# Two-layer edge-conditioned GNN: in layer 0 ScalarE issues the loads and message stores and SyncE only the stores of the sums; in layer 1 the copy of the message sums comes first in a step; two boundary tables are loaded inside the loop

### What does this kernel compute?

```python
def _L0_gnn_ref(x, edge_index, edge_attr, W1, b1, W2, b2, root, bias, ln_w, ln_b):
    src, dst = edge_index
    h = jax.nn.silu(edge_attr @ W1 + b1)
    We = (h @ W2 + b2).reshape(-1, IN_C, OUT_C)
    msg = jnp.einsum('ei,eio->eo', x[src], We)
    summed = jax.ops.segment_sum(msg, dst, num_segments=N_NODES)
    cnt = jax.ops.segment_sum(jnp.ones_like(dst, dtype=x.dtype), dst, num_segments=N_NODES)
    out = summed / jnp.maximum(cnt, 1.0)[:, None] + x @ root + bias
    return jax.nn.silu(_layernorm(out, ln_w, ln_b) + x)

def _L1_gnn_ref(feat, efeat, W_msg, b_msg, W_attn, b_attn, src, dst):
    w_m = (efeat @ W_msg + b_msg).reshape(E, in_f, -1)
    w_a = (efeat @ W_attn + b_attn).reshape(E, in_f, -1)
    h_src = feat[src][:, :, None]
    e1, e2 = w_m * h_src, w_a * h_src
    seg_max = jax.ops.segment_max(e2, dst, num_segments=N)
    ex = jnp.exp(e2 - seg_max[dst])
    attn = ex / jax.ops.segment_sum(ex, dst, num_segments=N)[dst]
    return jax.ops.segment_sum(e1 * attn, dst, num_segments=N).sum(axis=1)

h = jnp.maximum(_layernorm(x, axis=-1), 0.0)
x = x + _L0_gnn_ref(h, edge_index, edge_attr_8, ...)
h = jnp.maximum(_layernorm(x, axis=-1), 0.0)
x = x + _L1_gnn_ref(h, edge_attr_16, ..., src, dst)
```

### What does the change do?

In layer 0 SyncE keeps only the sum stores in its loop. ScalarE issues, at the start of its chunk and before it copies the transposed rows, the message store of the chunk before, the edge load, and by turns the load of the node rows and of the attributes to be split, or the load of source indices. In layer 1 ScalarE's copy of the message sums goes from fourth place to first in its step. At step 188 of 196 SyncE loads six of the seven groups of the first two boundary tables, into a part of the buffer that nothing else uses then; the seventh group and the other two tables are loaded after the loop as before. In the tail, the first two blocks' sums are placed one after each half of the boundary work instead of both after the two halves.

```diff
+EARLY = 2
+ASIDE = 8 * (STEPS // 8 - 1) + 4
 
 
...
-        top1, place[0] = place[0] - 2 * CT * C, base1
-        rows4 = [carve(EP, EG * W).rearrange("p (g w) -> p g w", g=EG) for _ in range(4)]
+        top1 = place[0] - 2 * CT * C
+        rows4 = [carve(EP, EG * W).rearrange("p (g w) -> p g w", g=EG) for _ in range(EARLY)]
+        place[0] = base1
+        rows4 += [carve(EP, EG * W).rearrange("p (g w) -> p g w", g=EG) for _ in range(4 - EARLY)]
         place[0] = base1 + 10 * ENDS
...
+        def load_pair(eng, i, q):
+
+            g = 2 * i + q
+            if later(i, g - 1):
+                eng.wait_ge(l0_hx, g - 1)
+            n = chunks_of(i, q)
+            for b in range(n):
+                eng.dma_start(xin[q][:, b, CT:, :].rearrange("p (j t) c -> p j (t c)", j=2),
+                             x_blk[:, bass.ds(4 * g + 2 * b, 2), :]).then_inc(l0_x[q], 16)
+
+        def load_src(eng, i, q):
+
+            g = 2 * i + q
+            if later(i, g - 1):
+                eng.wait_ge(l0_c, g - 1)
+            eng.dma_start(src0[q], src_cols[:, bass.ds(2 * g * CT, 2 * CT)]).then_inc(l0_src[q], 16)
+
+        def load_edges(eng, i, q, b):
+
+            c = 4 * i + 2 * q + b
+            if later(i, c - 1):
+                eng.wait_ge(l0_z, c - 1)
+            eng.dma_start(ea8[b][0:K8, :], ea8T[:, bass.ds(c * CE, CE)]).then_inc(l0_in[b], 16)
+
+        def load_split(eng, i, q):
+
+            g, cols = 2 * i + q, split_cols(i, q)
+            if later(i, g):
+                eng.wait_ge(sp_r, 2 * g - 1)
+            eng.dma_start(spx[:, 0:cols], ea16T.rearrange("c (b n) -> (c b) n", b=8)[:, bass.ds(g * SPLITC, cols)]
+                         ).then_inc(sp_in, 16)
+
+        def keep_msg(eng, i, q, b):
+
+            c = 4 * i + 2 * q + b
+            eng.wait_ge(l0_msg, c + 1)
+            eng.dma_start(msg_tab[bass.ds(c * CT, CT), :, :].rearrange("t p c -> p t c"), msg[b]
+                         ).then_inc(l0_kept[b], 16)
+
+        def after(i, q, b, n):
+
+            k = 2 * q + b + n
+            return i + k // 4, k // 2 % 2, k % 2
+
...
-            def chunk(i, q, b, last=False):
-                first = isinstance(i, int) and 4 * i + 2 * q + b == 0
-                full = not isinstance(i, int)
-                if b == 1:
-                    p = after(i, q, 0, 6)
-                    if full or 2 * p[0] + p[1] < PAIRS:
-                        load_src(p[0], p[1])
-                if b == 0:
-                    p = after(i, q, 0, 4)
-                    if full or 2 * p[0] + p[1] < PAIRS:
-                        load_pair(p[0], p[1])
-                    if not first:
-                        load_split(i, q)
-                a = after(i, q, b, 2)
-                if full or 4 * a[0] + 2 * a[1] + a[2] < NCH:
-                    load_edges(*a)
-                if not first:
+            def chunk(i, q, b):
+                if not (isinstance(i, int) and 4 * i + 2 * q + b == 0):
                     for part in range(3):
                         put(*before(i, q, b), part)
-                keep_msg(i, q, b)
-
-            load_src(0, 0)
+
+            load_src(sp, 0, 0)
             sp.wait_ge(s_rows, 1)
-            load_pair(0, 0)
-            load_edges(0, 0, 0)
+            load_pair(sp, 0, 0)
+            load_edges(sp, 0, 0, 0)
...
-            load_src(1, 0)
-            chunk(0, 0, 0)
             sp.wait_ge(s_row, 1)
             sp.wait_ge(s_zeroed, 64)
             for c in range(1, 4):
...
+            def ends_of(m, lo_, hi_):
+                return row_tab[m, :, :, :].rearrange("t q w -> (t q) w").rearrange("(g p) w -> p g w", p=EP)[:, lo_:hi_, :]
+
             def slot(i, k):
 
+                if isinstance(i, int) and 8 * i + k == ASIDE:
+                    for q in range(2):
+                        sp.wait_ge(l1_rowd[q], 16 * (ASIDE - 2))
+                    for m in range(min(EARLY, 2)):
+                        sp.dma_start(rows4[m][:, 0:EG - 1, :], ends_of(m, 0, EG - 1)).then_inc(b_early, 16)
+                    if EARLY > 2:
+                        for q in range(2):
+                            sp.wait_ge(l1_rowl[q], 8 * (ASIDE - 4))
+                        sp.dma_start(rows4[2][:, 0:EG - 1, :], ends_of(2, 0, EG - 1)).then_inc(b_early, 16)
                 if valid(i, k - 6):
                     n, q = 8 * i + k - 6, k % 2
                     sp.wait_ge(l1_ac, n + 1)
...
                 sp.wait_ge(l1_rowa[q], 8 * STEPS)
             sp.wait_ge(l1_F, STEPS)
             for m in range(4):
-                sp.dma_start(rows4[m], row_tab[m, :, :, :].rearrange("t q w -> (t q) w")
-                             .rearrange("(g p) w -> p g w", p=EP)).then_inc(b_in, 16)
+                first = EG - 1 if m < EARLY else 0
+                sp.dma_start(rows4[m][:, first:, :], ends_of(m, first, EG)).then_inc(b_in, 16)
 
 
...
                 c = 4 * i + 2 * q + b
                 g = 2 * i + q
                 first = isinstance(c, int) and c == 0
+                full = not isinstance(i, int)
                 if first:
                     act.wait_ge(first_hx, 1)
                 else:
                     act.wait_ge(l0_hx, g + 1)
+                    keep_msg(act, *((i, q, 0) if b else (i, 0, 1) if q else (i - 1, 1, 1)))
+                a = after(i, q, b, 2)
+                if full or 4 * a[0] + 2 * a[1] + a[2] < NCH:
+                    load_edges(act, *a)
+                if not full and c == 1:
+                    load_src(act, 1, 0)
+                    load_pair(act, 1, 0)
+                elif b == 0 and not first:
+                    p = after(i, q, 0, 4)
+                    if full or 2 * p[0] + p[1] < PAIRS:
+                        load_pair(act, p[0], p[1])
+                    load_split(act, i, q)
+                if not full and c == 2:
+                    load_src(act, 1, 1)
+                elif b == 1 and (full or c > 1):
+                    p = after(i, q, 0, 6)
+                    if full or 2 * p[0] + p[1] < PAIRS:
+                        load_src(act, p[0], p[1])
                 act.wait_ge(l0_ht, c + 1)
                 wait_pos(act, l0_root, c)
                 nc.scalar.activation(hT, bank[4][:, 0:256].rearrange("p (g e) -> p g e", g=2), ACT.Copy
...
                     chunk(i, c // 2, c % 2)
             for c in range(4 * (PAIRS // 2 - 1), NCH):
                 chunk(c // 4, c // 2 % 2, c % 2, last=(c == NCH - 1))
+            keep_msg(act, PAIRS // 2, 0, 0)
             for k in range(1, 3):
                 cast(PAIRS // 2, 0, k)
 
...
             rows_rstd(0, 0)
 
             def slot(i, k):
+                if valid(i, k - 6):
+                    n, q = 8 * i + k - 6, (k - 6) % 2
+                    act.wait_ge(l1_F, n + 1)
+                    wait_pos(act, l1_rowa[q], 8 * (n - (k - 6) % 2))
+                    wait_pos(act, l1_Fc, n - 1)
+                    nc.scalar.activation(asum[q], bank[6][0:P, :], ACT.Copy).then_inc(l1_ac, 1)
                 if valid(i, k - 2):
                     n, q = 8 * i + k - 2, k % 2
                     act.wait_ge(l1_MT, n + 1)
...
                     nc.scalar.activation(lnd[q], both(bank[5][0:P, :]), ACT.Ln).then_inc(l1_ln, 1)
                     act.wait_ge(l1_ln, n + 1)
                     nc.scalar.activation(both(bank[5][0:P, :]), lnd[q], ACT.Exp, scale=-1.0).then_inc(l1_R, 1)
-                if valid(i, k - 6):
-                    n, q = 8 * i + k - 6, (k - 6) % 2
-                    act.wait_ge(l1_F, n + 1)
-                    wait_pos(act, l1_rowa[q], 8 * (n - (k - 6) % 2))
-                    wait_pos(act, l1_Fc, n - 1)
-                    nc.scalar.activation(asum[q], bank[6][0:P, :], ACT.Copy).then_inc(l1_ac, 1)
                 if valid(i, k - 1):
                     n, b, s, q = 8 * i + k - 1, ((k - 1) % 8) // 4, (k - 1) % 4, (k - 1) % 2
                     act.wait_ge(l1_apart, n + 1)
...
                     rows_rstd(i, k // 4 + 1)
 
             run_slots(act, slot)
+            act.wait_ge(b_early, 16 * EARLY)
             act.wait_ge(b_in, 64)
             nc.scalar.activation(rows4[2], rows4[2], ACT.Exp).then_inc(b_row, 1)
             for j in range(12):
...
                 cols = 4 * EP if r == 0 else ENDS - 4 * EP
                 nc.scalar.activation(bound1[:, m, h, r * 4 * EP:r * 4 * EP + cols], bank[j % 8][:, 0:cols],
                                      ACT.Copy).then_inc(b_Tc, 1)
-            act.wait_ge(b_d, 1)
+            act.wait_ge(b_d, 2)
             nc.scalar.activation(bm_c[:, :, :], bm_c[:, :, :], ACT.Exp).then_inc(b_x, 1)
             nc.scalar.activation(bm_w[:, :, :], bm_w[:, :, :], ACT.Exp).then_inc(b_x, 1)
             for h in range(2):
...
             rows_relu(0, 0, m)
             run_slots(dve, slot, ch, LINKS1)
 
-            dve.wait_ge(b_in, 64)
-            V.tensor_tensor(rows4[0], rows4[0], rows4[1], ALU.subtract).then_inc(b_row, 1)
-
             V.tensor_scalar(bm_nf, live_e[:, :], 2.0, -1.0, ALU.mult, ALU.add)
```

(52 more changed lines are left out.)

### What did one profiled run look like?

One profiled execution on the slowest core, in us unless ns is written; L12 is line 12 of the kernel. 1 busy time (PEld: TensorE's weight loads), 2 busy tenths in 40 slices (PEclk: granted clock), 3 DMA queues, 4 the chain that ended last, 5 costly groups with the idle time before them and its releaser, 6 DMA issues.

```text
span 2041.1 us, 39180 instructions
## 1 busy us (share of the span) xinstructions
PE 1545.3 (76%) x7464; PEld 1125.2 (55%) x7464; DVE 1705.2 (84%) x3488; ACT 1326.3 (65%) x3142; POOL 1178.1 (58%) x1196
## 2 busy tenths in 40 slices
PE   4587777777777569648888888888888888888711
PEld 2355454544545365226666666666666666667511
DVE  7888888788879579549999999999999999999752
ACT  1355444454445554139888898998889898989720
POOL 6666666656654000046777777777777777777431
PEclk7799999899899789769999999999999999999955
DMA  6633333333333433422222232222223222222155
GB/s 199 188 77 78 78 78 77 77 69 78 78 77 82 128 101 95 127 72 82 57 60 77 57 82 57 74 65 61 79 58 82 58 77 63 62 78 59 32 160 157
DMA packets 287692, 173.26 MB, mean 85 GB/s; under 512 B 103634, under 2 KB 269424, under 8 KB 287500
## 3 DMA queue, kind: packets, MB, share of 16 engines
q1 hardware_dynamic: 233892, 150.79, 26.0%
q0 software_dynamic: 38240, 9.70, 4.5%
q10 hardware_dynamic: 15466, 11.86, 1.8%
HBM read 104.79 MB, written 68.28 MB: 85 GB/s over the span
## 4 chain that ended last, share of the span: by engine, by line
PE 39%; issue 15%; ACT 15%; SPq 12%; DVE 11%; DMA 7%; POOL 1%; ACTq 1%; DVEq 0%; POOLq 0%
PE psum L1012 10%; PE psum L990 8%; ACT arena L1224 6%; ACT arena L1232 5%; SPq L504 5%; PE psum L970 4%; PE psum L958 4%; PE psum L981 4%; SPq L505 4%; DMA out_dram<-arena 2%; DMA msg_tab<-arena 2%; PE psum L821 2%; DVE arena L1500 1%; PE psum L841 1%; DVE arena L1548 1%
## 5 line engine op out<-in xcount | busy, mean ns | idle before, releaser
L766 POOL DMA_INDIRECT arena<-x_tab,arena x392 | 372.9, 951 | 349.1 <-DMA arena<-in_src_cols_dram 220.2
L735 POOL DMA_INDIRECT arena<-in_x_dram,arena x392 | 403.3, 1029 | 240.2 <-issue 126.0
L776 POOL DMA_INDIRECT ft_tab<-arena x392 | 384.3, 980 | 143.1 <-issue 116.7
L1881 DVE TENSOR_TENSOR arena<-psum,arena 128x512 f32<-128x512 f32 x392 | 268.8, 686 | 63.6 <-PE psum L958 51.8
L1012 PE MATMUL psum<-arena 128*128 128x256 f32 x784 | 217.4, 400 | 121.3 <-ACT arena L1232 121.2
L821 PE MATMUL psum<-w_sb,arena 128*128 128x256 f32 x784 | 217.5, 412 | 70.6 <-DVE arena L1500 67.1
L1906 DVE TENSOR_TENSOR_SCAN arena<-arena,psum 128x256 f32<-128x256 f32 x392 | 246.2, 670 | 0.8 <-PE psum L981 0.8
L1012 PEld LDWEIGHTS psum<-arena 128*128 128x128 f32 x784 | 133.4, 189 | 204.8 <-issue 162.8
L1001 PE MATMUL psum<-arena 128*128 128x256 f32 x784 | 223.1, 387 | 2.3 <-ACT arena L1219 2.3
L990 PE MATMUL psum<-arena 128*128 128x256 f32 x784 | 201.8, 380 | 0.1
L821 PEld LDWEIGHTS psum<-w_sb,arena 128*128 128x128 f32 x784 | 143.9, 199 | 101.9 <-DVE arena L1500 77.4
(11 more groups left out here) (219 smaller groups left out, 3385.6 us busy)
## 6 DMA issues: line engine op xcount, KB each, us to landing
agg_tab<-arena SPq DMA_DIRECT2D x392, 68.0 KB
arena<-flag_tab SPq DMA_DIRECT2D x49, 512.0 KB
arena<-dst_tab SPq DMA_DIRECT2D x49, 512.0 KB
row_tab<-arena SPq DMA_DIRECT2D x784, 4.0 KB
agg_tab<-arena SPq DMA_DIRECT2D x4, 1666.0 KB, 13.1
arena<-agg_tab SPq DMA_DIRECT2D x8, 816.0 KB, 4.9
arena<-in_x_dram SPq DMA_DIRECT2D x50, 128.0 KB, 4.2
arena<-in_x_dram,arena POOLq DMA_INDIRECT x392, 4.4
```

The costliest lines, as they stand in the source:

```text
L735: pool.indirect_dma_start(out=xin[q][:, b, t, :], out_offset=None, in_=x, in_offset=bass.IndirectOffsetOnAxis(ap=src0[q][:, b * CT + t:b * ...
L766: pool.indirect_dma_start(out=rows1[b][:, t, :], out_offset=None, in_=x1_tab, in_offset=bass.IndirectOffsetOnAxis(ap=src1[b][:, t:t + 1], ...
L776: pool.indirect_dma_start(out=ft_tab, out_offset=bass.IndirectOffsetOnAxis(ap=sc1[b][:, t:t + 1], axis=0), in_=fts[b][:, t, :], in_offset= ...
L1881: V.tensor_tensor(En[k % 8][:, t, :, :].rearrange("p m (o i) -> p m o i", i=C), bank[t][0:P, :].rearrange("p (m o i) -> p m o i", m=2, i=C ...
```

### What were the times without the change?

| | |
|---|---|
| median of 3 runs | 2042.4 us (2038.2 to 2046.61) |
| the profiled execution's own time | 2043.32 us |
| its span | 2041.1 us |
| granted TensorE clock, mean | 0.919 |
| busy: DVE | 1705.2 us (84%) |
| busy: PE | 1545.3 us (76%) |
| busy: ACT | 1326.3 us (65%) |
| busy: POOL | 1178.1 us (58%) |

### What was predicted before the run?

SyncE's queue was taken to bound layer 0, and a cycle between TensorE and ScalarE layer 1, with VectorE's work next. Gains of 65 + 50 + 9 = 124 us gave 2042 - 124 = 1918 us, range 1880 to 1970 us.

### What happened to the run time?

New time over old: 0.954, so faster.

The changed kernel takes 1947.06 us (median; 1944.26 to 1951.26) where the kernel before takes 2040.3 us in the same runs: a ratio of 0.954, with a 95% interval of 0.951 to 0.957, or 93 us less. The forecast was 1918 us with a range of 1880 to 1970 us.

A forecast was written before the change was run, and what follows sets the result against it.

The forecast's parts named there:

- SyncE sets layer 0's pace: Layer 0: sum-store trains start 13.2 us apart, the first takes 9.1 us; moving issues spares SyncE some 10 us a chunk.
- its strongest rival: Layer 0: only the message store's place behind the train cost time; moving it ahead gives 2000 us or less.
- The pace passes to VectorE at no charge for ScalarE's issues: Layer 0: VectorE, busy 565 of 700 us, becomes the bound; ScalarE's issues fall mostly where it waits for TensorE.
- my 65 us: Layer 0's gain: 52 us of VectorE's message wait plus some 13 us for loads issued earlier.
- the mechanism: Layer 1: copy first fills ScalarE's 96.7 us wait and ends TensorE's 121.2 us wait for the copy.
- the term: Layer 1: a gain of 50 us, of at most 76 us that VectorE's work leaves.
- The tail: Tail: about half the boundary tables loaded early gives 7 us, an earlier first block sum 2 us.
- The strongest way to a loss: Layer 0: ScalarE's issues delay hidden values and one-hots, 2.5 us over 49 chunks, 122 us back; about 2090 us.

### Why was the prediction right in its direction and range, and too large in its gain?

The main cause of the 93 us: in layer 0 SyncE, which does no arithmetic, set the pace of the kernel before, and the change took enough from it that VectorE sets the pace now. A turn of four chunks went from about 53.6 to 47.8 us. When SyncE was given four loads a chunk that nothing reads, with addresses and waits that follow the loop's counter, while all real loads stayed on ScalarE, a turn took about 53.2 us again and the kernel 1997.2 us: 50 us were lost, the whole gain of layer 0 (47.7 us by the two traces). Layer 1's new order gave 37 us and the tail 8 us.

**SyncE sets layer 0's pace: right, but its stop at the loop's turn was overlooked.** I read it from two trains of eight sum stores that start 13.2 us apart and take 9.1 us. The step held against its strongest rival: with the message store put ahead of the train and still on SyncE, the kernel took 2040.8 us, no change at all, although VectorE's wait named that store; and with only the loads moved it took 1944.4 us, the whole gain. What I overlooked is the loop's turn. Once in four chunks 3.1 to 3.3 us passed between two of SyncE's issues, most of it right after its branch, and 50 instruction packets moved in 522 us, against 6 in 464 us in the changed kernel. By these lengths the stop was over half of the 5.8 us by which a turn got shorter; that is an estimate, since no run takes the stop away alone. Four added loads of fixed address brought neither back: SyncE then needed 47 us a turn and the kernel took 1950.8 us, so the number of issues alone was not the bound. The loads with register work brought both, and the old pace. The page "Runtime: NRT & Kernel Launch" of the Trainium skill says in its section on instruction fetch that a taken branch whose target is outside the window of held instructions stalls the engine until a DMA has fetched it. The packets and the gap at the branch agree with that. The gap stood in the two loops whose turn has 293 and 300 of SyncE's instructions in the trace, and in none of those with 286 or fewer. That the length brings it on fits but is not shown by itself.

**The pace passes to VectorE at no charge for ScalarE's issues: the step that failed.** I counted 65 us for layer 0, 52 us for VectorE's wait for the message store and 13 us for loads issued earlier, and it gave 48 us. Neither part named the cause: with the store put ahead of the train nothing was gained, and with all loads on ScalarE but SyncE loaded again nothing of the gain was left. Two things were left out besides. The first is at the start. ScalarE clears a large table with four stores in the third chunk, and the moved issues now stand in its queue right behind them:

```profile
68.32 7.80 ACTq L448 DMA_DIRECT2D ft_tab<-arena  x4
76.22 4.15 ACTq L506 DMA_DIRECT2D msg_tab<-arena  x1
80.41 5.02 ACTq L492 DMA_DIRECT2D arena<-in_ea8T_dram  x1
85.47 2.31 ACTq L477 DMA_DIRECT2D arena<-in_x_dram  x2
87.81 0.55 ACTq L499 DMA_DIRECT2D arena<-in_ea16T_dram  x1
88.41 0.44 ACTq L485 DMA_DIRECT2D arena<-in_src_cols_dram  x1
88.95 0.38 ACT L1108 ACTIVATE arena<-psum 128x256 f32<-128x256 f32 x1 [27.10 <-issue]
```

Issues that take 0.4 to 0.5 us each later take 4.15 and 5.02 us here, ScalarE does no arithmetic for 27 us (17 us at this place before), and VectorE waits 8.4 us at once. VectorE spreads each chunk's messages in one operation; from the second chunk's to the fifth's it took 65.8 us, where it took 59.3 us before. With the message store back on SyncE this wait was 4.3 us and this stretch 61.9 us, and the last sum store came 4 us earlier. The second is a limit that SyncE had hidden: ScalarE's squares, which stand behind its one-hots, now end last in every second chunk, and VectorE waited 36 us for them. With the squares put ahead of the one-hots the kernel took 1926.2 us, 21 us less, which is more than the 17 us that were missing in layer 0; so my 65 us were no measure of what VectorE could gain. This wait is not the price of the moved issues. In the chunks that end with squares they do fall where ScalarE waits for TensorE, as I had read it; in the others they put off ScalarE's copy of the transposed rows, by about 1.4 us a chunk (30.8 us in 21 chunks from 130 to 600 us), but VectorE's waits for TensorE come to only 3 us from 110 to 600 us. From the hidden values to the squares ScalarE takes 5.16 us in both kernels (505.77 to 510.93 us before, 405.53 to 410.69 us after). It is that VectorE's chunk got shorter and ScalarE's chain did not.

**Layer 1: the mechanism was right, the term too large.** I took 50 of the 76 us that VectorE had idle; 37 us came, and with the copy put back in fourth place the kernel took 1984.4 us, with TensorE's 121.2 us and ScalarE's 96.7 us of waits as before. VectorE is now busy for 953 of 994.6 us. TensorE still waits 99 us for the copy of the transposed maxima, which the new order delays. That 43 us of this wait did not hold the gain down is shown: with the copy of the sums second, it fell to 56.5 us and the kernel took 1944.4 us, at most some 3 us less. The 56.5 us that stayed are untested. That the rest is VectorE's work and the short pauses between its instructions was only argued, from its share of 96%.

**The tail: right.** Forecast 9 us, measured 8.3 us with the tail put back (1955.4 us). VectorE's wait for the boundary tables was 15 us and is 6.6 us in the changed kernel, and the two loads inside the loop cost layer 1 nothing that can be seen: its row stores took 994.8 us with them and 994.9 us without.

The sum of the terms was 124 us and 93 us came: 17 us are missing in layer 0, 13 us in layer 1 and 1 us in the tail. The strongest way to a loss, 2.5 us a chunk for ScalarE's issues on the path, did not come; their price for VectorE showed once, behind the clearing stores.

### What carries over to other kernels?

An engine that only issues transfers can be the bound while no busy share shows it: lay its queue over one whole turn of the loop, the turn itself included, and compare the sum with the pace of the busiest engine. When a wait for a transfer is named, ask whether the transfer was issued late, and because of what. Before issues are moved to another engine, look at what already stands in that engine's queue at the place where they land, and at which chain will end last once the first bound is gone.

### What did the runs show of the hardware that I had not expected?

- A SyncE loop can stall at each turn, 3.1 to 3.5 us here, beside about five more instruction packets of 8 KB a turn. The loops with 293 and 300 of SyncE's instructions in the trace of a turn had the stall, those with 238, 257 and 286 had not.
- A DMA issue can take ten times its usual time: 4.15 and 5.02 us for two small ones right behind four stores of 1.6 MB on the same engine, where it is 0.4 us in the loop.
- Moving loads from SyncE to ScalarE took issuing time from SyncE and gave it to ScalarE; the granted clock of the two stages and the landing of the sum stores (4.9 and 5.0 us) stayed. The page "DMA: Bandwidth & Descriptors" of the Trainium skill says that issuing from several engines saves only the issuing sequencer's time, since the transfers share the same DMA engines; the trace agrees, and here that time was the bound.
